# Masked probabilities zeroed on GpSimd, the first norm one turn earlier, and a new order of steps, in a pipelined transformer block

### Which function is being tuned?

```python
x = x + _self_attn(layer_norm(x, g1, b1), Wqkv, Wproj_sa, bproj_sa)
...
attn = jnp.einsum('bhtd,bhsd->bhts', q, k) * scale
causal = jnp.triu(jnp.ones((T, T), bool), k=1)
attn = jnp.where(causal, -jnp.inf, attn)
attn = jax.nn.softmax(attn, axis=-1)
out = jnp.einsum('bhts,bhsd->bhtd', attn, v)
```

### What was edited?

The two groups of mask matmuls in `scores_T` go. A new GpSimd step, `hide`, zeroes the entries above the diagonal in the diagonal block of `probs` after the exponentials; `weigh` waits for it. (The row maxima keep their masks.) The norm of stage P becomes a stage N of its own that runs one turn before P, with a new filling phase `fillx`. `ORDER` is written out anew as one list. The output buffer `y_sb` moves from one gate's tile to another's, and the wait of the cross-attention's exponentials for the stored output moves from their step 0 to step 2.

```diff
-        y_sb = t_r.rearrange("p a (b d) -> p (a b) d", d=D)
+        y_sb = t_u.rearrange("p a (b d) -> p (a b) d", d=D)
...
-                steps += [("A", "st", st)] if st < NS else []
+                steps += [("A", "st", st), ("A", "hide", st)] if st < NS else []
...
-            steps_of("Pload_p Aload_ctx Bproj.0 Bln2_stat.0 Bproj.1 Bln2_stat.1 Bln2_rstd") + attend(0, 1) + steps_of("Fnew") + attend(1, 2) + steps_of("Bv2")
...
-            + attend(9, 10) + steps_of("Bnegm2") + attend(10, 11) + steps_of("Pln1_norm Pln1T Bst2.0 Bst2.1 Pq Bpv2.0 Bpv2.1 Bst2.2 Bst2.3 Bnorm2.0 Bnorm2.1")
...
+        ORDER = steps_of(
+            "Ast.0 Ahide.0 Bproj.0 Nload_p Aload_ctx Bln2_stat.0 Ast.1 Bproj.1 Ahide.1 Fnew Bln2_stat.1 "
+            "Ffin_stat.0 Bln2_rstd Apv.0 Ast.2 Pln1T Ahide.2 Ffin_rstd Apv.1 Ast.3 Bln2_norm Ahide.3 Ffin_stat.1 "
+            "Bv2 Bln2T Apv.2 Ast.4 Ahide.4 Ffin_norm Bq2.0 Ffinish.0 Apv.3 Anorm.0 Ffinish.1 Ast.5 Ahide.5 Bmax2.0 "
+            "Apv.4 Bmax2.1 Ast.6 Ahide.6 Ffinish.2 Apv.5 Bmax2.2 Ast.7 Ahide.7 Apv.6 Bmax2.3 Ffinish.3 Ast.8 "
+            "Bsplit2 Ahide.8 Pq Apv.7 Anorm.1 Ast.9 Ahide.9 Bnegm2 BtokT Apv.8 Bst2.0 Bst2.1 Pk Ast.10 Bpv2.0 "
+            "Bpv2.1 Ahide.10 Bst2.2 Pstack0 Bst2.3 Apv.9 Ast.11 Ahide.11 Pprepare Bnorm2.0 Apv.10 Bnorm2.1 "
+            "Bnorm2.2 Bpv2.2 Bnorm2.3 Ast.12 Pload_rest Ahide.12 Bbias_b Apv.11 Anorm.2 Bpv2.3 Ast.13 Ahide.13 "
+            "Aprepare.1 Bproj2.0 Bproj2.1 Bln3_stat.0 Apv.12 Ast.14 Ahide.14 Apv.13 Bln3_stat.1 Bln3_rstd Ast.15 "
+            "Ahide.15 Pmax.0 Bln3_norm Pmax.1 Apv.14 Bbias_c Apv.15 Anorm.3 Btable_gelu Pv.0 Bln3T Pmax.2 Pmax.3 "
...
+            "BinnT Brb.0 Brb.1 Psplit ActxT Bu.0 Nln1_stat.0 Bu.1 Nln1_stat.1 Nln1_stat.2 Aload_x Nln1_stat.3 "
+            "Nln1_norm Pnegm Bn.0 Bn.1 Abias_a Ak2 Aready Nln1_rstd ")
...
-        AHEAD = {"P": 3, "A": 2, "B": 1, "F": 0}
+        AHEAD = {"N": 4, "P": 3, "A": 2, "B": 1, "F": 0}
...
+            def hide(b, st):
...
+                kb = st % NT
+                pool.wait_ge(S["exp_done"], n("exp_done", b, 2 * st + 2))
+                block = probs[:, st % 2, :, kb * P:kb * P + P]
+                pool.affine_select(out=block, in_=block, compare_op=ALU.is_ge, fill=0.0, base=0,
+                                   pattern=[[0, HG], [1, P]], channel_multiplier=-1).then_inc(S["hidden"], 1)
...
-                elif u == 0:
+                elif u == 2 and now.phase != "fill2":
                     act.wait_ge(S["y_stored"], n("y_stored", b, 0))
...
                     for i in range(2):
-                        pe.matmul(ps[:, i, 0:T - kb * P], k_st[64 * i:64 * i + SA_KM, m, kb * P:kb * P + P],
-                                  q_st[64 * i:64 * i + SA_KM, m, kb * P:T], start=True, stop=False)
-                    for s in range(2):
-                        for i in range(2):
-                            rows, cols_s = slice(64 * i, 64 * i + 64), slice(64 * s, 64 * s + 64)
-                            last = pe.matmul(ps[:, i, cols_s], mask_bf[rows, s, :], halves_bf[rows, s, cols_s],
-                                             start=False, stop=(s == 1))
+                        last = pe.matmul(ps[:, i, 0:T - kb * P], k_st[64 * i:64 * i + SA_KM, m, kb * P:kb * P + P],
+                                         q_st[64 * i:64 * i + SA_KM, m, kb * P:T], start=True, stop=True)
                     last.then_inc(filled(now, ("st", u)), 1)
...
-                pe.wait_ge(S["exp_done"], n("exp_done", b, 2 * st + 2))
+                pe.wait_ge(S["hidden"], n("hidden", b, st + 1))
```

More of the change, by code:

```diff
@@ L203, in maxes @@
             return [("P", "max", u) for u in range(lo, hi)]
-        ORDER = (
-            steps_of("Pload_p Aload_ctx Bproj.0 Bln2_stat.0 Bproj.1 Bln2_stat.1 Bln2_rstd") + attend(0, 1) + steps_of("Fnew") + attend(1, 2) + steps_of("Bv2")
[L207 to L210, removed]
-            + attend(9, 10) + steps_of("Bnegm2") + attend(10, 11) + steps_of("Pln1_norm Pln1T Bst2.0 Bst2.1 Pq Bpv2.0 Bpv2.1 Bst2.2 Bst2.3 Bnorm2.0 Bnorm2.1")
-            + attend(11, 12) + steps_of("Bpv2.2 Bnorm2.2 Bpv2.3 Bnorm2.3")
-            + attend(12, 13) + steps_of("Pk Pprepare.0 Pstack0") + attend(13, 14) + steps_of("Bproj2.0 Bln3_stat.0 Bproj2.1 Bln3_stat.1 Bln3_rstd Aprepare.1") + attend(14, 15) + steps_of("Bln3_norm Bbias_c")
-            + attend(15, 18) + steps_of("Pstack1 Pload_rest Btable_gelu Pv.0 Bln3T Pv.1 Bff1.0"))
@@ L215, in build @@
[L215 to L237, removed]
@@ L241, in build @@
-        AHEAD = {"P": 3, "A": 2, "B": 1, "F": 0}
-        PHASES = {"fill0": (-3, "P"), "fill1": (-2, "AP"), "fill2": (-1, "BAP"), "loop": (0, "FBAP"),
+        ORDER = steps_of(
[15 rows of a table added]
+        NORM = steps_of("Nln1_stat.0 Nln1_stat.1 Nln1_stat.2 Nln1_stat.3 Nln1_rstd Nln1_norm")
+        ORDERS = {"fillx": steps_of("Nload_p") + NORM, "fill0": steps_of("Pln1T Nload_p Pq Pk Pprepare.0 Pstack0 Pstack1 Pload_rest Pv.0 Pv.1") + NORM
+            + maxes(0, NMAX) + steps_of("Psplit Pnegm"),
+            "fill1": (
+            steps_of("Aload_ctx Aload_x") + attend(0, 2) + steps_of("Pln1T Nload_p Pq") + attend(2, 4) + steps_of("Pk") + attend(4, 8)
+            + steps_of("Pstack0") + attend(8, 16) + maxes(0, 2) + attend(16, 18) + steps_of("Pstack1 Aprepare.1 Pv.0 Pv.1") + maxes(2, NMAX)
+            + steps_of("Psplit Pnegm Abias_a Aready ActxT Ak2 Av2") + NORM)}
@@ L243, in build @@
+        AHEAD = {"N": 4, "P": 3, "A": 2, "B": 1, "F": 0}
+        PHASES = {"fillx": (-4, "N"), "fill0": (-3, "PN"), "fill1": (-2, "APN"), "fill2": (-1, "BAPN"), "loop": (0, "FBAPN"),
                   "drain0": (B - 3, "FBA"), "drain1": (B - 2, "FB"), "drain2": (B - 1, "F")}
@@ L245, in build @@
                   for name, (j, stages) in PHASES.items()}
-        BEFORE = {"fill0": [], "fill1": ["fill0"], "fill2": ["fill1"], "loop": ["fill2", "loop"],
+        BEFORE = {"fillx": [], "fill0": ["fillx"], "fill1": ["fill0"], "fill2": ["fill1"], "loop": ["fill2", "loop"],
                   "drain0": ["loop"], "drain1": ["drain0"], "drain2": ["drain1"]}
@@ L275, in build @@
             ("max_stacked", 64),
-            ("exp_done", len(ST_UNITS)), ("pv_used", NG * NT),
+            ("exp_done", len(ST_UNITS)), ("hidden", NS), ("pv_used", NG * NT),
             ("pv_turned", NG), ("sum_inv", NG), ("pv_divided", NG), ("att_done", NG // 2), ("x1_done", 2),
@@ L362, in __init__ @@
             def __init__(self):
-                self.phase, self.j = "fill0", 0
+                self.phase, self.j = "fillx", 0
             def batch(self, stage):
@@ L421, in run @@
                         for stage, name, i in order:
-                            if name in steps:
+                            if name in steps and sum(now.batch(stage)) < B:
                                 steps[name](now.batch(stage), i)
@@ L490, in load_p @@
             def load_p(b, _):
-                if now.phase == "fill0":
+                if now.phase == "fillx":
                     return
@@ L638, in finish @@
                     pool.dma_start(out_v[b[0] + b[1]], y_sb[:, :, :]).then_inc(S["y_stored"], 16)
-            run(pool, now, {**{f"{ln}_rstd": root(ln) for ln in NORMS},
+            def hide(b, st):
[4 more added lines that the diff above has]
+                                   pattern=[[0, HG], [1, P]], channel_multiplier=-1).then_inc(S["hidden"], 1)
+            run(pool, now, {"hide": hide, **{f"{ln}_rstd": root(ln) for ln in NORMS},
                             "bias_a": bias(xs, bproj_sa_row, "x_res_in", 16, "x_biased"),
```

### What did one profiled run look like?

The page is one execution under the profiler, slowest core; times in us unless marked ns, Lnnn a source line. Parts: engine busy times, 40 slices in busy tenths (PEclk is TensorE's granted clock), DMA queues, the critical chain, the costliest instruction groups (busy, mean ns, idle before and its releaser), DMA issues.

```text
span 2331.9 us, 37008 instructions
## 1 busy us (share of the span) xinstructions
PE 2174.1 (93%) x14788; PEld 1312.8 (56%) x14788; DVE 1420.3 (61%) x2828; ACT 1000.8 (43%) x1683; POOL 347.9 (15%) x463
## 2 busy tenths in 40 slices
PE   4889999999999999999999999999999999999876
PEld 2355647565564756556474655657556565746453
DVE  4465657566575756657575666757566675755443
ACT  1425354453535445353543525354462534445232
POOL 1000021201102020120202012020200202020211
PEclk8679999999999999999999999999999999999888
DMA  7413012030301303020120302113020211200000
GB/s 170 128 39 91 10 41 81 22 91 22 96 14 40 82 22 91 22 91 19 40 82 22 91 22 83 27 40 74 31 91 22 76 34 40 73 22 1 10 10 9
DMA packets 82475, 120.72 MB, mean 52 GB/s; under 512 B 15360, under 2 KB 38080, under 8 KB 82304
## 3 DMA queue, kind: packets, MB, share of 16 engines
q1 hardware_dynamic: 80000, 109.96, 16.9%
q0 software_dynamic: 2304, 8.39, 1.0%
HBM read 75.32 MB, written 41.94 MB: 50 GB/s over the span
## 4 chain that ended last, share of the span: by engine, by line
PE 84%; DVE 7%; ACT 6%; issue 1%; SPq 1%; POOL 1%; DMA 0%; DVEq 0%; ACTq 0%; POOLq 0%
PE bank L1306 11%; PE bank L1069 8%; PE acc L1187 7%; PE wide L1170 6%; PE bank L1239 5%; PE bank L1226 5%; PE wide L1124 4%; PE bank L1057 4%; PE bank L1254 3%; PE wide L1198 3%; PE bank L1244 3%; PE bank L1258 3%; PE bank L1255 3%; PE bank L1214 3%; PE acc L1306 3%; PE bank L1145 2%
## 5 line engine op out<-in xcount | busy, mean ns | idle before, releaser
L728 ACT ACTIVATE probs<-wide 128x1024 f32<-128x1024 f32 (+3 forms) x512 | 334.8, 704 | 302.2 <-PE wide L1175 300.3
L892 DVE TENSOR_REDUCE negm<-wide 128x2 f32<-128x768 f32 (+3 forms) x352 | 383.1, 1120 | 18.8 <-PE wide L1132 16.9
L615 POOL TENSOR_TENSOR rstd<-ve,neg_half 128x4 f32<-128x4 f32 x96 | 97.5, 1016 | 1911.2 <-DVE ve L849 1911.2
L1124 PE MATMUL wide<-k_st,q_st 48*128 48x128 f32 (+3 forms) x1024 | 185.8, 408 | 19.6 <-DMA k_st<-d_k 10.0
L1170 PE MATMUL wide<-q_st,k_st 50*128 50x512 f32 (+3 forms) x1024 | 190.4, 406 | 11.6 <-ACT probs L728 6.2
L1187 PE MATMUL acc<-probs,v_sa 128*32 128x512 f32 (+3 forms) x2048 | 192.7, 449 | 3.5 <-DVE weighed_sb L923 3.4
L1170 PEld LDWEIGHTS wide<-q_st,k_st 50*128 50x128 f32 x1024 | 97.7, 187 | 149.1 <-issue 76.9
L1124 PEld LDWEIGHTS wide<-k_st,q_st 48*128 48x128 f32 x1024 | 92.4, 197 | 107.2 <-issue 67.5
L1254 PE MATMUL bank<-wff_hi,gT_hi 128*128 128x256 f32 x512 | 149.2, 291 | 0.0
L1255 PE MATMUL bank<-wff_lo,gT_hi 128*128 128x256 f32 x512 | 142.9, 279 | 0.0
L1258 PE MATMUL bank<-wff_hi,gT_lo 128*128 128x256 f32 x512 | 142.8, 279 | 0.0
(11 more groups left out here) (165 smaller groups left out, 4154.0 us busy)
## 6 DMA issues: line engine op xcount, KB each, us to landing
q_st<-d_q SPq DMA_DIRECT2D x192, 128.0 KB, 3.3
k_st<-d_k SPq DMA_DIRECT2D x192, 128.0 KB, 3.4
d_q<-parts SPq DMA_DIRECT2D x64, 256.0 KB, 2.0
d_k<-parts SPq DMA_DIRECT2D x64, 256.0 KB, 2.0
x_ln<-in_x_dram SPq DMA_DIRECT2D x16, 512.0 KB, 4.2
xs<-in_x_dram SPq DMA_DIRECT2D x16, 512.0 KB, 3.9
out_dram<-gates POOLq DMA_DIRECT2D x16, 512.0 KB, 3.4
gates<-in_L_xattn_Wff_dram SPq DMA_DIRECT2D x2, 1024.0 KB, 6.7
```

What stands on the lines that cost most here:

```text
L728: act.activation(probs[:, st % 2, 2 * pr:2 * pr + 2, kb * P:T], ps[:, :, 0:T - kb * P], ACT.Exp, scale=ATT_SCALE).then_inc(S["exp_done"], 1)
L892: dve.tensor_reduce(negm[:, qb, h:h + 2 * per].rearrange("p (m e) -> p e m", e=2), ps[:, :, 0:per * w].rearrange("p a (h w) -> p a h w", w ...
L1124: pe.matmul(ps[:, e, at:at + w], q_st[64 * e:64 * e + SA_K, m, qb * P:qb * P + P], k_st[64 * e:64 * e + SA_K, m, 0:w], start=(i < 2), stop ...
```

### How fast was the old version?

| what | before |
|---|---|
| median of 3 runs | 2331.49 us (2331.18 to 2337.17) |
| the profiled execution: own time, span | 2333.65 us, 2331.9 us |
| busy share: TensorE, its weight loads, VectorE, ScalarE, GpSimd | 93%, 56%, 61%, 43%, 15% |
| mask matmuls of the transposed scores (L1175), 2048 of them | 120.1 us busy |
| score matmuls (L1170), 1024 | 190.4 us busy |
| weighing matmuls (L1187), 2048 | 192.7 us busy |
| score matmuls waiting for exponentials | 6.2 us in all |
| chain that ended last: TensorE, VectorE, ScalarE | 84%, 7%, 6% |

### What was predicted before the run?

The prediction took TensorE to bound the kernel. From 2331 us it took 61 for the masks, added 10 for zeroing not hidden and took 15 for the new order with the early norm: 2265 us, range 2215 to 2310.

### Did it help?

Change in run time: -1.1%.

The kernel after takes 2305.52 us (median of 4, 2301.56 to 2308.20) against 2331.34 us (median of 4): the ratio is 0.9885, with a 95% interval of 0.9869 to 0.9901. It is faster by 26 us, where 66 us were forecast. That is 1.1%, clear of the noise, but less than the 2% from which on a kernel is called faster here: by that measure it is the same, to which the forecast gave a chance of 0.06. The profiled execution took 2301.56 us, the fastest of the four, with a span of 2299.8 us.

A forecast was written before the change was run, and what follows sets the result against it.

The forecast's parts named there:

- TensorE bounds the steady state: In the 600 us from 1400 TensorE is busy 582.90 us at full clock, leaving at most 3% idle to win.
- The mask matmuls were priced at 0.12 us for each of 512 groups of four: Transposed scores: removing 2048 mask matmuls saves about 61 us, nearly all on the path; bounds 25 to 100 us.
- The zeroing on GpSimd is hidden, but for 10 us: Between exponentials and weighing: 256 selections of some 0.6 us each, mostly hidden by other work; 10 us allowed where not.
- The rival that the forecast named: Weighing waits for GpSimd behind 3 us biases, 0.4 us in each of 256 steps, 102 us; ends near 2370 us; slower 0.10.
- The new order, with the early norm, gains 15 us: Earlier first norm takes GpSimd's 1 us root and VectorE's four normalisations out of the queries' way: 15 us of idle time.

### Why the direction was right and the size wrong

The kernel became faster by 26 us (2331.34 to 2305.52 us) where 66 us were forecast. The main cause of the gain is the removal of the mask matmuls, and the main cause of the shortfall is that they were worth half of what was summed: with them alone left out, in the old order, the kernel took 2302.3 us against 2331.5 us, 29 us and not 61.

- **TensorE bounds the steady state.** Right. It was busy 97% of it before and is busy 96% after.

- **The mask matmuls were priced at 0.12 us for each of 512 groups of four, 61 us, nearly all of it on the path.** This step failed: they were worth 29 us. The 0.12 us was read rightly as the time from a group's start to the next matmul's (3.97 us a turn over 32 groups is 0.124 us). But it isn't what goes when the masks go. Without them the score matmuls occupy 9.75 us a turn instead of 7.87, and the 1.88 us more stand in five of the 16 self-attention steps, where a score matmul then waits for ScalarE's exponentials to free its bank (four steps) or the next work for VectorE's norm (one): the masks had filled time in which TensorE would have waited. An undisturbed turn fell from 136.6 to 134.7 us: 1.9 us, or 0.06 us a group. In the very step that the price was read from, leaving out the masks saved nothing (0.67 us with them, 0.73 without), since the next matmul then waited for VectorE. The two removals, in the old order (1.9 us) and in the new one (2.0 us), agree.
 The Trainium skill, "Perfetto Trace Analysis", section "Identifying the Most-Contended Engine", says that TensorE's busy share is not a good measure of how close a kernel is to the most it can reach, because pipelined instructions look smaller in the trace. That busy time misleads is so here too, but to the other side: the masks were 120.1 us of busy time, some 63 us from start to start, and 29 us of time.

- **The zeroing on GpSimd is hidden, but for 10 us.** Right for this change: TensorE waited for it 2.6 us in the whole run, and one takes 0.66 us (0.6 estimated). It is the new order that hides it. With the zeroing put into the old order the kernel took 2517.3 us, 215 us more than without masks or zeroing, and TensorE waited 123.7 us for GpSimd: the longest wait of a turn, 3.9 us, came from a zeroing that stood behind a bias of 2.76 us that itself waited for VectorE, and much of the rest of the 215 us went to half clock, in three or four places of every turn. The rival that the forecast named, weighing that waits for GpSimd behind biases, is real, and the swap without the new list was 8% slower than the kernel before.
 The Trainium skill, "TensorE: Matmul & The Clock Gate", section "Architectural detail: the array is 16× 32×32, not 1× 128×128", says that GpSimd takes its instructions strictly first in, first out, core by core. The trace agrees: the exponentials for that zeroing were done at 817.88 us, and it began at 822.42, as the bias ended.

- **The new order, with the early norm, gains 15 us.** About right for an undisturbed turn: with masks in the new order one takes 135.5 us against 136.6, 1.1 us, 14 us over 13 turns. What the early norm alone is worth was not tried.

- **What the sum left out: the clock.** In the main loop of the profiled execution before, half clock stood once; after, in four of 13 turns, which took 135.2 to 137.9 us instead of 133.5. That took back 11 us. It doesn't need the zeroing: the new order with masks had half clock in 12 of 13 turns and took 2359 us, slower than before. Nor does it need the new order: the old order with the masks alone left out had it in 3 of 13 turns of its profiled execution, during a wait of 1.00 us, and the old order with the zeroing in all 13. So how the 11 us divide between the two changes isn't shown. For the new order the place is: TensorE waits 1.11 us there, ahead of sixteen matmuls of 64 columns (the routing scores). With two matmuls put into that wait these falls were gone, and the new order with masks took 2323 us. So that wait calls for the falls at this place; whether the matmuls of 64 columns have a part in it was not tried. The wait alone is not enough: in the kernel after it stands in all 13 turns, and the fall that follows it in three. In the kernel after the same filling removed them too, but short falls at other waits and 0.4 us a turn for the two matmuls made up for it: 2303.8 us. Why one program has the fall in a few turns and another in nearly all stays open.

Of the profiled execution's 32 us, then: 13 turns with 2.0 us for the masks (-26) and 1.1 us for the order (-14), the clock +11, fill and end -3. The medians are 26 us apart, since the profiled execution before was 2 us above its median and the three other executions of the kernel after were 2 to 7 us longer than the profiled one, at a mean granted clock of 0.954 to 0.956 instead of 0.959.

### What carries over to other kernels?

The time from an instruction's start to the next one's start is not yet what its removal saves: here it was 0.12 us a group, and the removal gave 0.06. What stands next may have to wait for another engine anyway, so price it by what ends next at each place. Work moved to an engine that runs its list in order is free only if nothing slow stands ahead of it in the list: the zeroing cost 215 us in one order, the half clock that came with its waits included, and 2.6 us of waiting in another. When an order is changed, look at the granted clock turn by turn; an idle microsecond beside matmuls of 64 columns was followed by half clock that cost 3 to 4 us more in a turn.

### What did the runs show of the hardware that was not expected?

- In a loop in which TensorE is busy 96% of the time, the granted clock fell to 0.50 (1.2 GHz) for 7 to 14 us after a wait of only 1.11 us that was followed by 16 matmuls of 64 columns. A turn with 10.3 us at this level lost 3.1 us. With the wait filled by two matmuls the falls at this place were gone, in two kernels.
- The falls can come back at the same place of nearly every turn: 12 of 13 turns in the new order with masks (139.9 us instead of 135.5), and all 13 with the routing scores later, where the wait was 2.25 us. An edit that only moved work on from one wait to another thus cost 29 us. In the kernel before, a wait of 1.00 us just behind the same 16 matmuls stood in every turn, and the clock fell there in one.
- GpSimd's selection over 128x512 elements took 660 ns on the mean beside a VectorE that was busy 62% of the time, and VectorE's row maxima took 1118 ns on the mean with it and 1120 ns in the kernel before. Its normalisations of 128x256 elements moved both ways, against the same order with masks: 192 of them took 443 ns instead of 408, and 64 others 496 instead of 631.
